# Products of keys and low band per head in four column tiles, instead of whole 128x128 chunks with a mask

## The diff under test

The product of a chunk becomes four products of 32x32, one for each head, and each writes 32 partitions of PSUM: partitions 32h to 32h+31 hold head h of each chunk, and the result of a piece is 128x128. `kv_sum` shrinks to 128x128 with it. `blocks` still writes the block-diagonal 128x512 `kv_blocks`: it reads each 32 columns of the sum four times and multiplies them with the mask.

```diff
--- before.py
+++ after.py
@@ -197,7 +197,7 @@
         l2 = sb("l2", [P, NC, M2])
         h2 = sb("h2", [P, NC, M2])
         keys = sb("keys", [P, NC, M2])
-        kv_sum = sb("kv_sum", [P, NC * P])
+        kv_sum = sb("kv_sum", [P, NC * HEAD])
         z_part = sb("z_part", [P, NC])
         z_sum = sb("z_sum", [P, NC])
         kv_blocks = sb("kv_blocks", [P, NC, P])
@@ -528,14 +528,22 @@
                     mm = pe.transpose(bank[:, n * P:(n + 1) * P], src, ident[:, :])
                 mm.then_inc(turned, 1)
 
-            def kv(a, batch, _):
-
-                pe.wait_ge(turn_out, NC * (a + 1))
+            def kv_products(bank, turned_kv):
+
                 for c in range(NC):
                     for n in range(2):
-                        mm = pe.matmul(ps_x[:, c * P:(c + 1) * P], kvt[:, c, n * P:(n + 1) * P],
-                                       kvt[:, c, (2 + n) * P:(3 + n) * P], start=(n == 0), stop=(n == 1))
-                mm.then_inc(kv_ready, 1)
+                        for h in range(CHUNK_HEADS):
+                            at = h * HEAD
+                            mm = pe.matmul(bank[at:at + HEAD, c * HEAD:(c + 1) * HEAD],
+                                           turned_kv[:, c, n * P + at:n * P + at + HEAD],
+                                           turned_kv[:, c, (2 + n) * P + at:(2 + n) * P + at + HEAD],
+                                           start=(n == 0), stop=(n == 1))
+                return mm
+
+            def kv(a, batch, _):
+
+                pe.wait_ge(turn_out, NC * (a + 1))
+                kv_products(ps_x, kvt).then_inc(kv_ready, 1)
 
             def dens(j, batch, _):
 
@@ -703,11 +711,7 @@
                 pe.wait_ge(turn_out, NC * (a + 1))
                 if a > 0:
                     pe.wait_ge(kv_added, a)
-                for c in range(NC):
-                    for n in range(2):
-                        mm = pe.matmul(ps_d[1][:, c * P:(c + 1) * P], kvt_pro[:, c, n * P:(n + 1) * P],
-                                       kvt_pro[:, c, (2 + n) * P:(3 + n) * P], start=(n == 0), stop=(n == 1))
-                mm.then_inc(kv_ready, 1)
+                kv_products(ps_d[1], kvt_pro).then_inc(kv_ready, 1)
 
             def pro_dens():
 
@@ -1262,13 +1266,16 @@
 
             def kv(a, batch, _):
                 dve.wait_ge(kv_ready, a + 1)
-                V.tensor_tensor(kv_sum[:, :], ps_x[:, :], kv_sum[:, :], ALU.add).then_inc(kv_added, 1)
+                V.tensor_tensor(kv_sum[:, :], ps_x[:, 0:NC * HEAD], kv_sum[:, :], ALU.add).then_inc(kv_added, 1)
 
             def blocks(a, batch, _):
 
                 dve.wait_ge(kv_added, PER_BATCH * (batch + 1))
-                V.tensor_tensor(kv_blocks[:, :, :], kv_sum[:, :].rearrange("p (c n) -> p c n", c=NC),
-                                mask[:, None, :].to_broadcast([P, NC, P]), ALU.mult).then_inc(blocks_step, 1)
+                V.tensor_tensor(kv_blocks[:, :, :].rearrange("p c (h n) -> p c h n", n=HEAD),
+                                kv_sum[:, :].rearrange("p (c n) -> p c n", c=NC)[:, :, None, :].to_broadcast(
+                                    [P, NC, CHUNK_HEADS, HEAD]),
+                                mask[:, None, :].to_broadcast([P, NC, P]).rearrange("p c (h n) -> p c h n", n=HEAD),
+                                ALU.mult).then_inc(blocks_step, 1)
                 dve.wait_ge(keys_step, N_KEYS * PER_BATCH * (batch + 1))
                 for c in range(NC):
                     V.tensor_scalar(z_heads[:, c, :], head_of[:, :], z_sum[:, c:c + 1], None, ALU.mult
@@ -1460,12 +1467,15 @@
 
             def pro_kv_add(a):
                 dve.wait_ge(kv_ready, a + 1)
-                V.tensor_tensor(kv_sum[:, :], ps_d[1][:, :], kv_sum[:, :], ALU.add).then_inc(kv_added, 1)
+                V.tensor_tensor(kv_sum[:, :], ps_d[1][:, 0:NC * HEAD], kv_sum[:, :], ALU.add).then_inc(kv_added, 1)
 
             def pro_blocks():
                 dve.wait_ge(kv_added, PER_BATCH)
-                V.tensor_tensor(kv_blocks[:, :, :], kv_sum[:, :].rearrange("p (c n) -> p c n", c=NC),
-                                mask[:, None, :].to_broadcast([P, NC, P]), ALU.mult).then_inc(blocks_step, 1)
+                V.tensor_tensor(kv_blocks[:, :, :].rearrange("p c (h n) -> p c h n", n=HEAD),
+                                kv_sum[:, :].rearrange("p (c n) -> p c n", c=NC)[:, :, None, :].to_broadcast(
+                                    [P, NC, CHUNK_HEADS, HEAD]),
+                                mask[:, None, :].to_broadcast([P, NC, P]).rearrange("p c (h n) -> p c h n", n=HEAD),
+                                ALU.mult).then_inc(blocks_step, 1)
 
             def pro_attend(c):
                 n = (2, 3, 0, 1).index(c)
```

More of the change, by code:

```diff
@@ L529, in turn @@
                 mm.then_inc(turned, 1)
+            def kv_products(bank, turned_kv):
+                for c in range(NC):
+                    for n in range(2):
+                        for h in range(CHUNK_HEADS):
[5 more added lines that the diff above has]
+                return mm
             def kv(a, batch, _):
                 pe.wait_ge(turn_out, NC * (a + 1))
-                for c in range(NC):
-                    for n in range(2):
-                        mm = pe.matmul(ps_x[:, c * P:(c + 1) * P], kvt[:, c, n * P:(n + 1) * P],
-                                       kvt[:, c, (2 + n) * P:(3 + n) * P], start=(n == 0), stop=(n == 1))
-                mm.then_inc(kv_ready, 1)
+                kv_products(ps_x, kvt).then_inc(kv_ready, 1)
             def dens(j, batch, _):
```

## The computation

```python
def linear_attention(x, num_heads):            # 16 heads, d = 32
    h = x.reshape(B, N, num_heads, d)
    q = jax.nn.elu(h) + 1.0
    k = q
    v = h
    kv = jnp.einsum('bnhd,bnhe->bhde', k, v)
    z = k.sum(axis=1)
    num = jnp.einsum('bnhd,bhde->bnhe', q, kv)
    den = jnp.einsum('bnhd,bhd->bnh', q, z)[..., None] + ATTN_EPS
    return (num / den).reshape(B, N, C)
...
low = linear_attention(low, NUM_HEADS)
...
x = _layernorm(x + _L0_attn_ref(...))
x = _layernorm(x + _L0_ffn_ref(x, ...))        # silu(x wg) * (x wu), times wd
```

## Where the time went without the edit

| | |
|---|---|
| median of 3 runs | 1227.29 us (1227.18 to 1227.74) |
| the profiled execution: time, span | 1224.58 us, 1222.8 us |
| TensorE matmul busy | 1196.3 us (98%) |
| TensorE weight load busy | 627.9 us (51%) |
| VectorE busy | 987.2 us (81%) |
| ScalarE busy | 671.8 us (55%) |
| GpSimd busy | 308.1 us (25%) |
| mean granted TensorE clock | 0.995 |

### Profiler output for the unedited kernel

The page is one execution under the profiler, slowest core; times in us unless marked ns, Lnnn a source line. Parts: engine busy times, 40 slices in busy tenths (PEclk is TensorE's granted clock), DMA queues, the critical chain, the costliest instruction groups (busy, mean ns, idle before and its releaser), DMA issues.

```text
span 1222.8 us, 18475 instructions
## 1 busy us (share of the span) xinstructions
PE 1196.3 (98%) x5936; PEld 627.9 (51%) x5936; DVE 987.2 (81%) x1981; ACT 671.8 (55%) x1395; POOL 308.1 (25%) x730
## 2 busy tenths in 40 slices
PE   7989899999999999999999999999999999999997
PEld 6878454455444554455444444454445444454443
DVE  7998799998999999996998779966996789845231
ACT  6863553577456753576446653565346544465342
POOL 0014212052123422052122412152213313132101
PEclk9999899999999999999999999999999999999999
DMA  7777410323103420313103310311121311010000
GB/s 237 233 191 151 156 30 14 139 65 127 35 27 130 141 57 12 104 53 104 35 19 104 96 36 10 104 61 61 35 86 35 104 27 36 27 52 1 1 35 35
DMA packets 51866, 91.81 MB, mean 75 GB/s; under 512 B 8896, under 2 KB 28608, under 8 KB 50880
## 3 DMA queue, kind: packets, MB, share of 16 engines
q1 hardware_dynamic: 50048, 86.01, 21.9%
q0 software_dynamic: 1728, 4.72, 2.2%
HBM read 65.99 MB, written 25.19 MB: 75 GB/s over the span
## 4 chain that ended last, share of the span: by engine, by line
PE 80%; DVE 8%; issue 4%; POOL 3%; ACT 3%; DMA 2%; SPq 0%; DVEq 0%; POOLq 0%; ACTq 0%
PE ps_gate L614 13%; PE ps_up L614 13%; PE ps_up L615 13%; PE ps_gate L615 13%; PE ps_down L633 11%; PE ps_down L632 11%; PE ps_y L597 2%; PE ps_x L579 2%; DVE l L1207 2%; DVE h L1207 1%; DVE hid L1207 1%; PE ps_x L558 1%; PE ps_down L783 1%; POOL rs L1136 1%; ACT junk_r L878 1%
## 5 line engine op out<-in xcount | busy, mean ns | idle before, releaser
L614 PE MATMUL ps_gate<-x_hi,w 128*128 128x512 f16 x768 | 292.2, 381 | 1.6 <-DVE x_lo L1388 1.6
L614 PE MATMUL ps_up<-x_hi,w 128*128 128x512 f16 x768 | 292.0, 380 | 0.5 <-DVE h_f L1603 0.5
L615 PE MATMUL ps_gate<-x_lo,w 128*128 128x512 f16 x768 | 292.1, 380 | 0.0
L615 PE MATMUL ps_up<-x_lo,w 128*128 128x512 f16 x768 | 291.7, 380 | 0.0
L632 PE MATMUL ps_down<-w,hid 128*128 128x512 f16 x768 | 291.1, 379 | 0.5 <-DVE hid L1590 0.3
L633 PE MATMUL ps_down<-w,hid 128*128 128x512 f16 x768 | 291.1, 379 | 0.0
L1080 ACT ACTIVATE h_f<-ps_gate 128x512 f32<-128x512 f32 x192 | 114.2, 595 | 266.5 <-PE ps_gate L615 265.4
L1603 DVE SCALAR_TENSOR_TENSOR h_f<-ps_up,h_f 128x512 f32<-128x512 f32 x192 | 131.9, 688 | 120.1 <-PE ps_up L615 112.1
L1072 ACT ACTIVATE hid<-h_f 128x512 f16<-128x512 f32 x192 | 119.7, 624 | 29.3 <-DVE h_f L1603 29.0
L1590 DVE TENSOR_TENSOR hid<-h_f,hid 128x512 f16<-128x512 f32 x192 | 130.7, 681 | 0.6 <-ACT hid L1072 0.3
L614 PEld LDWEIGHTS ps_up<-x_hi,w 128*128 128x128 f16 x768 | 75.3, 98 | 92.2 <-issue 1.1
(11 more groups left out here) (239 smaller groups left out, 1743.0 us busy)
## 6 DMA issues: line engine op xcount, KB each, us to landing
xt<-x_tok SPq DMA_DIRECT2D x64, 256.0 KB, 2.7
out<-x SPq DMA_DIRECT2D x64, 256.0 KB, 2.1
xa<-x_chan SPq DMA_DIRECT2D x28, 515.0 KB, 6.6
xb<-x_chan SPq DMA_DIRECT2D x7, 2060.0 KB, 8.7
w<-weights POOLq DMA_DIRECT2D x12, 384.0 KB, 9.3
att<-den SPq DMA_DIRECT2D x32, 129.5 KB, 2.7
q_in<-q_scratch SPq DMA_DIRECT2D x7, 518.0 KB, 4.3
h_in<-h_scratch SPq DMA_DIRECT2D x7, 518.0 KB, 5.8
```

The lines of the kernel that those rows point to most:

```text
L614: pe.matmul(ps_gu[k % 2][g][:, :], w, x1_hi[:, b, c, :], start=(c == 0), stop=False)
L615: mm = pe.matmul(ps_gu[k % 2][g][:, :], w, x1_lo[:, b, c, :], start=False, stop=(c == NC - 1))
```

## Forecast, written ahead of the run

The prediction took TensorE to bound the main loop (busy 110.29 of 112.00 us), VectorE close behind at 108.80. It summed 1227.3 - 2.4 (calls) - 0.4 (wait) - 0.3 (prologue) = 1224.2 us, range 1220.5 to 1229.0.

## Measured

Change in run time: -0.27%.

The changed kernel took 1223.35 us (median of 10 runs, 1219.66 to 1225.71), the kernel before, run beside it, 1226.77 us (1225.47 to 1227.74). The ratio is 0.9973, 95% interval 0.9963 to 0.9982, so the change saves 2.2 to 4.5 us, 3.4 us by the medians. Run once more on another occasion the changed kernel gave a ratio of 0.9980 (0.9969 to 0.9990).

A forecast was written before the change was run, and what follows sets the result against it.

The forecast's parts named there:

- The main term: Main loop, TensorE: four calls of the key products each save 0.6 us, 2.4 us in all.
- That column tiles overlap: TensorE: the denominators' eight instructions on four column tiles took 0.65 us together, two whole-width ones 0.60, so column tiles overlap.
- The size of a call: Key products on TensorE: a call of 64 instructions takes an estimated 1.2 us, between 0.8 and 1.8, instead of 1.79.
- The wait for the sum: Main loop: VectorE's sum shrinks from 0.68 to about 0.28 us; of TensorE's one 0.5 us wait, 0.4 us comes back.
- The prologue: Prologue: GpSimd's conversion of the weights doesn't wait for the sums and absorbs most of the gain; 0.3 us is left.
- The way to slower: Column tiles on TensorE: load and move don't overlap, 56 ns each, call 3.6 us, four add 7.2 us, 1234 us; slower 0.17.

## Afterwards

### Why the prediction was right, and where its terms were off

The forecast was 1224.2 us against 1227.3, a gain of 3.1 us, from a sum of three terms: 2.4 us in four calls on TensorE, 0.4 us of a wait for VectorE's sum, 0.3 us in the prologue. Measured were 1223.35 us beside 1226.77, 3.4 us less, with an interval from 2.2 to 4.5 us. The total was right. The main term was too small for each call, it was counted once too often, and the prologue gave nothing that could be measured; the errors nearly cancel, and that the total came out within 0.3 us is partly luck.

**The main cause.** In the loop TensorE hardly idles (99.77 of the 100 us from 200 us on, in both profiles), so what a call takes there is time of the kernel, unless another engine holds the iteration. The four calls in the loop were 16 instructions in 1.79 us each and became 64 instructions in 0.69 us. Between the last FFN matmul ahead of a call and the first behind it 2.00 us became 1.00 us, and in three of the four calls that 1.0 us came back in the time. Measured between two fixed matmuls of the loop that enclose all four calls, the stretch went from 549.18 to 545.86 us, 3.3 us less. With the column tiles and the narrow sum in the loop alone, the kernel took 1222.43 us, ratio 0.9972 to the kernel before, the whole gain; with them in the prologue alone it took 1225.08 us beside 1225.11, ratio 1.0000 (0.9990 to 1.0009).

**That column tiles overlap** was read from the denominators, which already used them: eight instructions on four tiles in 0.65 us, where two on the whole width took 0.60. These are durations; from the first start to the last they are 0.27 us for the eight and 0.22 us for the two, with 0.38 us for one instruction of either. This step was right, and one run shows that it carries the gain. With the same 64 instructions in another order, sixteen in a row on one tile and then the next tile, a call took 1.84 us (28.8 ns for each instruction) and not 0.69 (10.8 ns), the stretch of the loop was 549.3 us, that of the kernel before again, and the kernel took 1227.05 us, 0.6 to 3.2 us above before (the loop explains 0.15 us of that, the rest is open). A small piece is thus not cheap by itself: on one tile the pieces follow each other at a quarter of the 112 ns that a whole chunk's instruction had, and there are four times as many of them, so nothing is won. The Trainium skill, page "TensorE: Matmul & The Clock Gate", section "Part 3: Packing small matmuls — row/col tiling", tells the same of its own measurement: matmuls on different tiles run concurrently, and three column tiles with 32 weight columns and 512 moving ones gave a speedup of 2.38. The trace agrees: here four tiles in turn gave 1.84 / 0.69 = 2.7 times the rate of one for a whole call, and 27.2 / 9 = 3.0 times from start to start inside it.

**The size of a call** was the term that was mis-sized. The forecast had bounds of 0.8 us (12 ns for each instruction, the spacing of the denominators' weight loads) and 1.8 us (28 ns, a quarter of 112) and took 1.2 us in between. The bounds were the two cases: the tiles in turn gave 0.69 us, a little under the lower one, and the tiles one after the other gave 1.84 us, the upper one. The changed kernel goes to the next tile after each product, as the denominators do (the 12 ns come from their eight loads, 0.19 us less 0.11 for the last one, over seven steps), so the lower bound was the nearer model, and the middle had no row behind it. Instead of the 0.6 us expected a call is 1.1 us shorter; 0.1 us of it goes where the FFN's full-width matmuls change to column tiles, since the first load of a tile started only with its product, 0.31 us behind the start of the matmul ahead of it, while the first product of a whole chunk started 0.21 us behind that, its load hidden. Net, 1.0 us a call.

**The wait for the sum** was a wrong step. The forecast let the first call of the loop give its gain and the wait give 0.4 us on top. In that place VectorE is nearly as full as TensorE and stands behind: before, it reached the sum 3.3 us after the call was over (at 160.99, the call having ended by 157.67), after the change 4.3 us (159.00 and 154.66). Counted from a matmul of the same iteration ahead of the call, that is 24.56 us before and 24.57 after, so nothing of the shorter call reached it. So the 1.0 us that TensorE saved was turned into waiting; its wait for the sum grew from 0.5 to 1.1 us, and what came back was only that the sum takes 0.28 us and no longer 0.68. With column tiles but the sum at its old 512 columns the wait was 1.5 us and the stretch 546.27 us: the first call then gave nothing, the three others 2.9 us. (That kernel took 1224.39 us, 0.5 to 2.8 us below before; why it kept less than the 2.9 us of its loop is not shown.) With whole chunks on TensorE and a sum that leaves out three quarters of the columns the stretch was 548.83 us: 0.35 us. Three calls at 1.0 us and 0.4 us make the 3.3 us measured. VectorE's total saving of eight times 0.4 us is visible as busy time (983.7 us after 987.2) and but for those 0.4 us lay off the path.

**The prologue** was expected to absorb most of its gain, since its chain of waits runs through a DMA and GpSimd's conversion of the weights; 0.3 us were kept. It absorbed all that can be measured: with the change in the prologue alone the ratio to before was 1.0000 (0.9990 to 1.0009), so no run shows the 0.3 us, nor excludes them. Busy us and counts from 20 to 80 us, in the order TensorE, its weight loads, VectorE, ScalarE, GpSimd, then the granted clock, the share of the DMA engines and GB/s, before and after:

```profile
20.00:80.00 60.00, 58.65 (x330) 50.11 (x329) 57.68 (x147) 47.20 (x115) 0.77 (x4) 1.00 0.73 236
```

```profile
20.00:80.00 60.00, 56.98 (x529) 46.76 (x528) 56.26 (x146) 48.40 (x119) 0.77 (x4) 1.00 0.74 236
```

TensorE works 1.7 us less there and VectorE 1.4 us less, but the conversion of the weights began at 83.50 instead of 82.59 us, and TensorE's wait for VectorE's first attention product grew from 1.5 to 2.6 us. Which of the DMA engines (busy to 0.74), GpSimd and the order of VectorE's program holds the prologue was not separated. What differs there is scatter rather than gain: two executions of the changed kernel reached the second FFN tile at 134.43 and 139.04 us, and took 545.86 and 545.87 us for the stretch behind it; the kernel before reached it at 136.43 us, and one with the prologue of before and the loop changed at 138.81. One part of that is seen in the profiles: in the later of the two executions of the changed kernel TensorE was granted 0.54 of its clock over 3.7 us of the convolutions and in the earlier one all of it, and the first FFN tile, partly at half clock in both, took 6.58 and 5.33 us. The profiled execution of the kernel before was at half clock in both places too. So the first profile of the changed kernel was a lucky one, the fastest of ten, and of the 5.0 us between its span and that of before 2.0 are not to be booked to the change.

**The way to slower** (load and move in series, 56 ns each, 1234 us) did not come. Even on one tile the pieces started every 27.2 ns, which is what the moving columns alone account for: with 259, 128 and 32 moving columns one instruction follows another after 218, 112 and 27.2 ns, 0.84 to 0.88 ns a column, though the first two load 128 weight columns and the third 32. So the loads add next to nothing and overlap with the moves. The page "TensorE: Matmul & The Clock Gate" of the Trainium skill states, in its list of what overlaps in the section "The mechanism", that a weight load overlaps with running matmuls only where the row groups differ. By that line the products here, which all use the 128 rows, would have had load and move in series. The trace disagrees: with one load and one product every 27.2 ns on the same tile, and 113 ns and 196 ns for one of each, several must be under way at once; the measurement decides. The same section of the Trainium skill also lets a load for the background weight buffer go ahead of running matmuls, which would fit; no run here shows that buffer.

Open: what limits the four tiles in turn to 9 ns from start to start, where 27.2 / 4 = 6.8 ns would be possible if they were wholly independent, and why the kernels with the wide sum and with the head outermost came out 1.8 and 1.4 us above what their loops explain.

### What to carry to other kernels

A block-diagonal product with blocks of 32 columns is worth doing in column tiles, on an engine that sets the pace, if successive products go round the four tiles; put the tile in the innermost loop, as the same instructions tile by tile gave nothing here. Look for an instruction stream of the same kind already in the trace and take its spacing from start to start (the denominators' loads had 12 ns, the new products 9), and not the middle between two bounds. And give each call its own account: where another engine is behind the producer, a shorter product only lengthens the wait, and only what that engine saves itself comes back.

### What the runs showed of the hardware

An f32 matmul instruction of 128 rows, 32 weight columns and 32 moving columns, its load included, cost 9 ns from start to start going round four column tiles (10.8 ns with the way back to the FFN counted in) and 27.2 ns on one tile (28.8), at full clock; the whole 128x128 instruction cost 112 ns. The change from full-width f16 matmuls to column tiles cost 0.1 us each time (0.31 us from start to start instead of 0.21), and the change back about as much (0.13 us). VectorE's addition from PSUM took 0.68 us for 512 columns and 0.28 us for 128.
